# Spatial answer plus two biases: a ScalarE copy and a GpSimd sum in place of two VectorE sums per half

### Which function is being tuned?

```python
# x: (b=2, t=16, p=64, d=128); four layers, 8 heads of 16
for i in range(4):
    xs  = layernorm(x.reshape(b * t, p, d), ln_s_g[i], ln_s_b[i])
    x_s = attention(xs, w_qkv_s[i], w_out_s[i], b_out_s[i]).reshape(b, t, p, d)   # spatial, 64 tokens
    xt  = layernorm((x + x_s).transpose(0, 2, 1, 3).reshape(b * p, t, d), ln_t_g[i], ln_t_b[i])
    x_t = attention(xt, w_qkv_t[i], w_out_t[i], b_out_t[i])                       # temporal, 16 tokens
    x_t = x_t.reshape(b, p, t, d).transpose(0, 2, 1, 3)
    x   = layernorm(x_s + x_t, ln_f_g[i], ln_f_b[i]) + x
# attention(...) ends in "out @ w_out + b_out"
# around this: x0 + result, then t + mixture_of_experts(layernorm(t)), 8 experts, top 2
```

### What was edited?

The two VectorE sums behind `stats.t` go. ScalarE has a new step `keep`, which copies the two banks of `small` into x_sum and frees them; GpSimd has a new step `both`, which adds b_both (the sum of both output biases) to x_sum in place, over the whole half in one instruction. VectorE's temporal `out` waits for that sum. `keep.s00` stands behind `turn.s10` and `keep.s10` behind `tail.t00` on ScalarE. On GpSimd `both.s00` stands between `bias.s10` and `bias.f00`; `both.s10` stands right before `bias.f10`, which in layers 0 to 2 is behind the next layer's `project.s00` and in layer 3 behind `project.t10`, ahead of `stats.f00`. The TensorE order is the same.

```diff
 ORDERS ACT
-        out.s00 normal.s10 turn.s10 normal.t00 turn.t00 part.s10 values.t00 values.s10 soft.s10 part.t00
+        out.s00 normal.s10 turn.s10 keep.s00 normal.t00 turn.t00 part.s10 values.t00 values.s10 soft.s10 part.t00
         head.s10 rest.s10 soft.s11 tail.s10 rest.s11 head.s11 tail.s11 soft.t00 out.s10 rest.t00 head.t00
-        tail.t00 normal.t10 turn.t10 out.t00 part.t10 normal.s00+ turn.s00+ soft.t10 values.t10 part.s00+
+        tail.t00 keep.s10 normal.t10 turn.t10 out.t00 part.t10 normal.s00+ turn.s00+ soft.t10 values.t10 part.s00+
 ORDERS POOL
-        bias.s00 stats.f10- stats.s10 stats.t00 project.s10 bias.s10 bias.f00 project.t00 stats.t10 project.t10
-        stats.f00 stats.s00+ project.s00+ bias.f10
+        bias.s00 stats.f10- stats.s10 stats.t00 project.s10 bias.s10 both.s00 bias.f00 project.t00 stats.t10 project.t10
+        stats.f00 stats.s00+ project.s00+ both.s10 bias.f10
 TAIL ACT
-        tail.s01@0 head.s01@0 out.s00@0 normal.s10@0 turn.s10@0 normal.t00@0 turn.t00@0 part.s10@0 values.t00@0
+        tail.s01@0 head.s01@0 out.s00@0 normal.s10@0 turn.s10@0 keep.s00@0 normal.t00@0 turn.t00@0 part.s10@0 values.t00@0
-        tail.s11@0 soft.t00@0 out.s10@0 rest.t00@0 head.t00@0 tail.t00@0 normal.t10@0 turn.t10@0 out.t00@0
+        tail.s11@0 soft.t00@0 out.s10@0 rest.t00@0 head.t00@0 tail.t00@0 keep.s10@0 normal.t10@0 turn.t10@0 out.t00@0
 TAIL POOL
-        bias.s00@0 stats.f10-@0 stats.s10@0 stats.t00@0 project.s10@0 project.t00@0 bias.s10@0 bias.f00@0
-        stats.t10@0 project.t10@0 bias.f10@0 stats.f00@0 stats.e00@0 send.e00@0 send.e02@0 send.e01@0 send.e06@0
+        bias.s00@0 stats.f10-@0 stats.s10@0 stats.t00@0 project.s10@0 project.t00@0 bias.s10@0 both.s00@0 bias.f00@0
+        stats.t10@0 project.t10@0 both.s10@0 bias.f10@0 stats.f00@0 stats.e00@0 send.e00@0 send.e02@0 send.e01@0 send.e06@0
...
+                elif q.step == "both":
+                    pool.wait_ge(both_ready, q.layer + 1)
+                    pool.wait_ge(kept, 2 * q.layer + q.half + 1)
+                    nc.gpsimd.tensor_tensor(x_sum[q.half][:, :, :], x_sum[q.half][:, :, :],
+                                            b_both[:, None, :].broadcast_to([P, HC, P]), ALU.add).then_inc(both_added, 1)
...
                         if q.half == 0:
+                            if n:
+
+                                pool.wait_ge(both_added, 2 * n)
...
+                if q.step == "keep":
+                    out_step = STEPS["out", q.layer, S, q.half, 0]
+                    for t in range(2):
+                        u = out_step.smalls + t
+
+                        act.wait_ge(mid_ready, 2 * (2 * q.layer + q.half) + t + 1)
+                        act.wait_ge(small_full, u + 1)
+                        nc.scalar.activation(flat(x_sum[q.half][:, 4 * t:4 * t + 4, :]), small[:, u % 2, :],
+                                             ACT.Copy).then_inc(small_free[u % 2], 1)
+                        wait_read(act, small_free, u)
+                    act.sem_inc(kept, 1)
...
-                    if q.kind == T:
-                        out_step = STEPS["out", q.layer, S, q.half, 0]
-                        for t in range(2):
-                            u = out_step.smalls + t
-                            nc.vector.tensor_tensor(x_sum[q.half][:, 4 * t:4 * t + 4, :], small[:, u % 2, :].rearrange("p (c n) -> p c n", n=P),
-                                                    b_both[:, None, :].broadcast_to([P, 4, P]),
-                                                    ALU.add).then_inc(small_free[u % 2], 1)
...
                 elif q.step == "out" and q.kind == S:
                     dve.wait_ge(bias_ready, STEPS["bias", q.layer, S, q.half, 0].nth + 1)
-                    dve.wait_ge(both_ready, q.layer + 1)
...
                 elif q.step == "out":
+                    dve.wait_ge(both_added, 2 * q.layer + q.half + 1)
```

More of the change, by code:

```diff
@@ L95 @@
     "DVE": ("stats", "normal", "final", "project", "soft", "rest", "divide", "out", "rank", "place", "origin", "tick", "merge"),
-    "ACT": ("normal", "turn", "values", "part", "soft", "rest", "head", "tail", "out", "rank", "tick"),
-    "POOL": ("stats", "project", "bias", "send", "tick"),
+    "ACT": ("keep", "normal", "turn", "values", "part", "soft", "rest", "head", "tail", "out", "rank", "tick"),
+    "POOL": ("stats", "project", "both", "bias", "send", "tick"),
 }
@@ L401, in metaformer @@
         bias_ready = sem("bias_ready")
+        kept = sem("kept")
+        both_added = sem("both_added")
         lifted = sem("lifted")
@@ L587, in _ @@
             for q in plan("ACT"):
-                if q.step == "normal":
+                if q.step == "keep":
[8 more added lines that the diff above has]
+                    act.sem_inc(kept, 1)
+                elif q.step == "normal":
                     stat = STEPS["stats", q.layer, q.kind, q.half, 0]
```

### Where does the old version spend its time?

How to read it: one execution, slowest core, us unless ns; L and a number is a source line. 1 busy time by engine, 2 the same in 40 slices (tenths; PEclk the granted TensorE clock), 3 DMA queues, 4 the chain that set the end, 5 groups by cost and what they waited for, 6 DMA issues and landing times.

```text
span 639.1 us, 19975 instructions
## 1 busy us (share of the span) xinstructions
PE 515.0 (81%) x8256; PEld 443.9 (69%) x8256; DVE 452.8 (71%) x1302; ACT 324.3 (51%) x539; POOL 252.8 (40%) x199
## 2 busy tenths in 40 slices
PE   6489988888798888878888788887877736999991
PEld 5367766667677766776677677666756636999991
DVE  4866858979875889796948977784789566434444
ACT  2345864386367537836754485367543504333330
POOL 5501801441272142425503261173143470777751
PEclk9869989989997998999989898996995767999997
DMA  5000006300000100000001000000003013114314
GB/s 149 2 2 2 3 2 220 144 3 19 1 4 3 35 2 3 2 19 2 4 2 34 4 2 19 2 2 3 2 2 134 27 43 97 56 55 146 121 34 148
DMA packets 17847, 24.74 MB, mean 39 GB/s; under 512 B 2880, under 2 KB 12480, under 8 KB 17696
## 3 DMA queue, kind: packets, MB, share of 16 engines
q1 hardware_dynamic: 15264, 18.30, 9.2%
q0 software_dynamic: 2496, 5.18, 2.4%
HBM read 17.25 MB, written 9.33 MB: 42 GB/s over the span
## 4 chain that ended last, share of the span: by engine, by line
PE 45%; DVE 27%; ACT 11%; issue 8%; POOL 6%; DMA 2%; SPq 0%; DVEq 0%; ACTq 0%; POOLq 0%
PE turn L720 8%; PE score L1009 7%; PE small L1021 6%; DVE stats L1043 5%; PE small L904 3%; ACT k L651 3%; DVE rope L1164 3%; PE score L854 3%; PE score L796 3%; PE small L956 3%; POOL rstd L523 2%; PE turn L741 2%; POOL dispatched L570 2%; PE small L770 2%; PE score L860 2%
## 5 line engine op out<-in xcount | busy, mean ns | idle before, releaser
L523 POOL TENSOR_TENSOR rstd<-veps,mhalf 128x8 f32<-128x8 f32 x28 | 46.3, 1654 | 242.3 <-DVE veps L1086 224.7
L1193 DVE TENSOR_REDUCE top<-score 128x16 f32<-128x1024 f32 (+1 forms) x48 | 58.4, 1217 | 19.0 <-PE score L854 18.1
L720 PE MATMUL turn<-ident,prob 128*128 128x128 f32 x384 | 60.9, 309 | 12.9 <-ACT k L651 4.8
L720 PEld LDWEIGHTS turn<-ident,prob 128*128 128x128 f32 x384 | 48.8, 159 | 21.6 <-issue 10.1
L668 ACT ACTIVATE probT<-turn 128x512 f32<-128x512 f32 x64 | 35.8, 598 | 48.1 <-PE turn L720 48.0
L658 ACT ACTIVATE prob<-prob 128x1024 f32<-128x1024 f32 x48 | 50.0, 1057 | 19.6 <-DVE prob L1195 19.4
L1195 DVE TENSOR_TENSOR prob<-score,top 128x1024 f32<-128x1024 f32 x48 | 58.7, 1224 | 1.7
L1009 PE MATMUL score<-xT,w_now 128*128 128x128 f32 x368 | 50.6, 283 | 4.0 <-issue 2.9
L579 POOL DMA_INDIRECT answers<-y_sb,home x46 | 44.4, 966 | 21.2 <-DVE y_sb L1330 12.5
L706 ACT ACTIVATE hT<-score 128x512 f32<-128x512 f32 x46 | 27.6, 599 | 48.6 <-PE score L1009 48.5
L1009 PEld LDWEIGHTS score<-xT,w_now 128*128 128x128 f32 x368 | 46.3, 198 | 4.8 <-issue 4.4
(11 more groups left out here) (140 smaller groups left out, 1195.0 us busy)
## 6 DMA issues: line engine op xcount, KB each, us to landing
w_all<-in_w SPq DMA_DIRECT2D x2, 2048.0 KB, 14.3
dispatched<-in_slots_init SPq DMA_DIRECT2D x2, 1518.0 KB, 10.4
slots<-dispatched SPq DMA_DIRECT2D x6, 396.0 KB, 4.3
pairs<-answers SPq DMA_DIRECT2D x8, 256.0 KB, 3.8
ws<-in_w_s SPq DMA_DIRECT2D x4, 257.0 KB, 2.8
wt<-in_w_t SPq DMA_DIRECT2D x4, 257.0 KB, 2.7
vec<-in_vec_in SPq DMA_DIRECT2D x4, 256.0 KB, 3.8
out_x<-x_in SPq DMA_DIRECT2D x8, 128.0 KB, 1.9
```

The lines of the kernel that those rows point to most:

```text
L523: nc.gpsimd.tensor_tensor(rstd[:, q.nth % 4, :], veps[:, q.nth % 4, :], mhalf[:, :], ALU.pow).then_inc(rstd_ready, 1)
L720: last = nc.tensor.transpose(turn[:, u % 2, j * P:(j + 1) * P], src, ident[:, :])
L1193: nc.vector.tensor_reduce(tops, mine, AX_X, ALU.max).then_inc(top_ready, 1)
```

### How long did it take before?

| | before |
|---|---|
| median of 3 runs (lowest to highest) | 638.13 us (637.9 to 642.11) |
| the profiled execution | 640.86 us, its span 639.1 us |
| mean granted TensorE clock | 0.911 |
| PE busy | 515.0 us (81%) |
| DVE (VectorE) busy | 452.8 us (71%) |
| ACT (ScalarE) busy | 324.3 us (51%) |
| POOL (GpSimd) busy | 252.8 us (40%) |
| chain that ended last | PE 45%, DVE 27%, ACT 11%, issue 8%, POOL 6%, DMA 2% |

### What was predicted before the run?

The prediction took the kernel to be bound by chains through VectorE. It summed 0 for the removed sums, plus 2.35, plus 0.6, about 3.0 us: 638.13 becomes 641.1 us, range 638.5 to 643.6.

### Faster or slower?

The edit cost 0.57% of the run time.

| | before | changed |
|---|---|---|
| median of 20 runs each, on the same chip (lowest to highest) | 641.28 us (637.76 to 643.95) | 645.01 us (640.61 to 648.93) |
| ratio, 95% interval | | 1.0057 [1.0032, 1.0082], that is +3.7 us [2.1, 5.3] |
| the profiled execution, its span | 640.86 us, 639.1 us | 644.71 us, 642.9 us |
| DVE busy | 452.8 us | 446.2 us |
| ACT busy | 324.3 us | 333.2 us |

The change is slower, by 0.57%. VectorE lost 6.6 us of busy time and the kernel gained nothing from it. (The eight pairs of removed sums had 10.2 us.

A forecast was written before the change was run, and what follows sets the result against it.

The forecast's parts named there:

- The removed VectorE sums are worth nothing: VectorE sums behind stats.t, 1.28 us per half, run while GpSimd computes rstd; removing them gains next to nothing.
- The sums and copies outside layer 3's half 1 cost nothing: Layers 0 to 2: GpSimd sums, about 2.35 us, fall where queries or rstd are not needed for several microseconds.
- The feared slowdown by seven more stalls: Seven other GpSimd sums hold up VectorE or delay queries, 1 us each, giving 648 us; slower by over 1%: 0.10.
- The sum ahead of rstd in layer 3, 2.35 us expected: Layer 3: both.s10 ahead of bias.f10 and stats.f00 delays the chain through rstd to the first send by 2.35 us.
- The late ScalarE copy, 0.6 us expected: Layer 3: ScalarE's copy frees the bank near 462.5 instead of 461.8; matmuls, division and normalization move by about 0.6 us.
- from a difference of 3.0 us to an absolute time: Whole kernel: a loss of about 3.0 us takes 638.13 us to 641.1 us.

### Why the difference was foreseen and the time was not

**Main cause of the measured slowdown.** In layer 3 the new GpSimd sum for half 1 stands in front of the reciprocal standard deviation (rstd) of the closing layer norm of half 0, and ScalarE's copy of the same half stands behind two other ScalarE copies while TensorE waits for the bank. From the last temporal rstd of half 1 to GpSimd's first send the changed kernel takes 43.88 us and the kernel before 41.04 us, 2.84 us more. With the sum alone moved into a gap of GpSimd the stretch is 2.25 us shorter; with the copy alone moved ahead of the two others it is 1.4 us shorter, more than the 0.56 us that the copy had cost; and with both moved the stretch is 40.24 us and the kernel takes 1.0005 [0.9973, 1.0037] of the time of the one before. One such sum added to the kernel before, with nothing else changed, lengthens the stretch by 2.43 us and the kernel by a ratio of 1.0074 [1.0042, 1.0107].

**The removed VectorE sums are worth nothing: right.** They ran while VectorE waited for GpSimd's rstd. Without them VectorE idles 1.75 us instead of 0.56 us, and the operation behind starts 1.92 us after the start of veps (the variances that GpSimd waits for) in both kernels. Busy time of DVE (VectorE) fell by 6.6 us, and none of it is to be found in the time.

**The sums and copies outside layer 3's half 1 cost nothing: nothing contradicts it, but up to about 3 us in all are not excluded.** From the first temporal rstd of layer 0 to the last one of layer 3 the two kernels take 402.72 and 402.85 us. The traces of the four variants of the changed kernel have 399.5 to 404.6 us there with the same program, so one pair of traces can't exclude a difference of a microsecond. The feared slowdown by seven more stalls, 7 us in all and to 648 us, did not come: with both steps of layer 3 moved, and the other seven sums and copies kept, the kernel took 1.0005 [0.9973, 1.0037] of the time before, at most 2.4 us more, with a stretch in layer 3 that is 0.80 us shorter than before. The reason is to be seen around these seven sums: VectorE works there on operations that read PSUM, and those are not held (below).

**The sum ahead of rstd in layer 3, 2.35 us expected: the size is right, with 2.24 to 2.25 us measured, and the account of it is half of the mechanism.** Most of the small rest is that the last sum took 2.35 us where it had taken 2.43 us. The forecast's sum reckons with one wait only, rstd in GpSimd's queue; that GpSimd's sums can hold VectorE's operations it names only as a danger for the other layers. In layer 3 they do hold VectorE's operations ahead of the closing one, and for as long (see below on why one sum costs its whole length). That this changed nothing in the number is luck, as the two waits end within 0.07 us of each other.

**The late ScalarE copy, 0.6 us expected: right, with 0.56 us measured.** TensorE's wait grew from 0.90 to 1.43 us.

**The step that failed: from a difference of 3.0 us to an absolute time.** The forecast of 641.1 us, 638.5 to 643.6, was put on 638.13 us, the median of three runs that already reached from 637.9 to 642.11. Twenty runs of the same kernel have a median of 641.28 us between 637.76 and 643.95. With that base the same sum gives 644.3 us; 645.01 us was measured. (In the two sets of runs beside the experiments the kernel before has 640.05 and 640.09 us.) So 3.15 of the 3.9 us by which the forecast was too low come from the base, and the range of 5 us was narrower than the scatter of single runs. The traces show where much of the scatter is: the stretch of the layers up to the last temporal rstd differs by up to 5 us between kernels that are the same there (399.5 to 404.6 us), while the offsets within layer 3 agree to some hundredths wherever the programs are the same, but for one execution: there the granted TensorE clock was 0.60 instead of 1.00 for 4.3 us, and everything behind came 1.66 us later.

**What remains open.** The timed difference is 3.7 us [2.1, 5.3] and the trace accounts for 2.84 us. This lies within the interval, but all timed kernels came out above their stretch to the first send: the kernel before with one more sum by 2.3 us (4.7 us against 2.43 us, interval from 2.7 us), the changed kernel with the sum moved by 1.2 us (1.8 against 0.59 us), the one with both moved by 1.1 us (0.3 against -0.80 us). The part behind the first send takes 136.2 to 138.1 us in the traces, without an order that would fit. One candidate is the granted TensorE clock, the mean of which over the timed runs was 0.904 in the changed kernel and 0.903 in the kernel with one more sum, 0.908 and 0.907 in the two others, and 0.909 and 0.910 in the kernel before beside them. No run here separates it from the rest, so whether something beside this stretch adds a microsecond wasn't settled.

**Why one sum costs its whole length.** Two waits end together. GpSimd takes rstd up only behind the sums that stand ahead of it, though its input was ready at 480.00 us: it starts at 484.67 us, in the kernel before at 481.11 us. And VectorE's x_nrm operations of the same layer norm are held while the sums run: eight of them take 6.53 us instead of 4.28 us and end at 486.44 us, 0.07 us after rstd. Removing the first wait alone is worth nothing: with rstd issued ahead of the three sums it was ready at 482.26 us, but the eight closing operations behind it were held instead and took 8.40 us where they otherwise take 2.19 us, and the first send came 3.2 us later than in the changed kernel (47.11 against 43.88 us after the last temporal rstd), of which 1.66 us is the lower TensorE clock of that execution and about 1.6 us the order. The Trainium skill, SBUF — State Buffer, in its section on the two separate sides of SBUF, says that VectorE and GpSimd share one pair of ports under an exclusive lock, that a VectorE operation with two SBUF inputs contends for it with a GpSimd instruction that reads SBUF, and that whichever starts first has it for its whole instruction while the other waits. The traces agree: a single held operation takes 2.3 to 2.5 us, about the length of one GpSimd sum (2.35 us).

### What carries over to other kernels?

Work taken from an engine is worth something only where that engine ends a wait; look at what it does right behind the removed instructions, and if it waits there for another engine, the gain is idle time. Work given to an "idle" engine is to be placed by the gap in its own order, since the same sum cost 2.25 us ahead of the one result that the chain wants and nothing 13 us further on; a sequence that holds other work in the last pass than in the repeated ones is to be read on its own. And forecast a difference as a difference: a median of three runs spread over 4 us is no base for a range of 5 us.

### What did the hardware show?

- A sum on GpSimd between SBUF tiles (128x1024 f32, 2.35 us) held VectorE's scalar_tensor_tensor with two SBUF tiles as inputs: single operations of 0.34 us took up to 2.5 us, eight of them took 4.28 us beside one such sum, 6.53 us beside two and 8.40 us beside three, against 2.18 us alone. The small tensor_scalar ahead of them (128x8, one SBUF input) was stretched from 0.17 to 0.45 us, to the boundary between two sums.
- VectorE operations that read PSUM, and the batch-norm statistics, which read one SBUF tile, were not held by the same sums: in layer 3 of the changed kernel four batch-norm statistics of x_sum took 0.87 us (from 477.96) beside the sum that began at 477.62, as everywhere else. Timeline of DVE in the changed kernel, 256 to 272 us, while GpSimd's sums ran from 258.72 to 266.13 us:

```profile
262.48 1.23 DVE L1207 TENSOR_REDUCE top<-score 128x16 f32<-128x1024 f32 x1 [0.51 <-PE score L875]
263.74 1.22 DVE L1209 TENSOR_TENSOR prob<-score,top 128x1024 f32<-128x1024 f32 x1
```

  They take 1.22 us there as elsewhere (mean 1218 and 1224 ns over the kernel).
- The granted TensorE clock differs from one execution to another at the same place of the same program. In the run with rstd ahead of the sums, two matmuls of 128x512 (f32) took 1.91 us, at a mean granted clock of 0.60 over 4.3 us (between the two levels, 1.2 and 2.4 GHz); in the changed kernel, whose program is the same up to there, they took 1.02 us at 1.00.
- ScalarE's copy of a PSUM bank into SBUF (128x512 f32) took 0.60 us, as against 0.68 us for VectorE's sum from it; the copy was not slower, only later.
